# Loading and folding the projection weights later, one table level split between VectorE and ScalarE, and unread products on TensorE

## The chip, the cores and the metric

One Trainium2 chip, 8 cores, one program on all of them; each core works on one of eight sequences and no core talks to another. The time is device microseconds of the slowest core, median of several executions.

## What is computed

For each sequence of 256 tokens: token logits, a small tower over them, and a quantised feed-forward block, with the two results added to the stream. Cut to what matters here:

```python
# _L0_tok_ref: order 4, vocabulary 1024
logits = b
for k in range(4):
    logits = logits + Wt[k][x[..., k]]            # four gathered rows per token
h = logits
# _L0_attn_ref on the layer-normalised h
h1 = einsum('blv,dv->bld', _layernorm(h), Win) + bin
for l in range(4):
    y = silu(layernorm(h1, l1w, l1b))
    y = sconv(y, p, last)                         # p ** t filter, t = 0..L-1
    h1 = h1 + y * scl
    y = silu(layernorm(h1, l2w, l2b) @ w1.T + b1) @ w2.T + b2
    h1 = h1 + y
h = h + layernorm(h1, lnl_w, lnl_b) @ Wout.T + bout
h = h + ffn(_layernorm(h))                        # int8-like products, silu(gate) * up
```

## The kernel before, in words

A core's 256 tokens are two tiles (tile 0, tile 1) of 128 tokens, one token to a partition. The work of every engine is one list written by hand in program order; the engines meet only at semaphores.

**Start (L221 to L238, L281 to L290).** SP loads small constants, then the projection weights `win` (512 KB, L226, the fifth load of its queue), and, once `split_biases` (L838) is done, moves three bias rows. GpSimd gathers the four context rows of tile 0 with `gather(0, k)` (L256; each 128 rows of 4 KB, 512 KB), one behind the other, and issues `gather(1, k)` when gather `k` of tile 0 has landed. SP loads the layers' weights `w1`, `w2` behind `gathered[1][2]` and `gathered[1][3]`.

**TensorE's start (L629 onwards).** `tok_float_bias(0)` (L482) writes the bias row into banks 2 and 3 with a one-row product, nine small columns are spread to layer-norm weights (L642, 128x128 products, two instructions each), and `context(0, k)` (L489) adds contexts 0 to 2 of tile 0 to the same banks by products with the identity, in two halves of 512 columns. `win_total` (L497) multiplies the folded projection weights by minus ones, which gives the column sums of `win`. `embed_turn` (L507) transposes h, `project(0)` (L516) multiplies by `win`. Then `conv_bias`, `context(1, 0)`, `conv_turn(0, 0)` (L535), `seed(0)` and `tok_bias(1)`, `context(1, 1)`, and tile 1's `embed_turn` and `project`.

**VectorE's start (L1009 onwards).** Constants, `unit_phase`, `split_biases`, then a table of powers (`rot`, `rot_tmp`) that doubles at each of 7 levels: `double_products(level)` (`square_products` on four columns, and two large products, L865 and L866) and `double_sums(level)` (`square_sums`, L872 and L873). Levels 0 to 5 are done ahead of `embed_sum(0)`, and `fold_win` (L892, one `tensor_reduce` of 128x1024 to 128x128) stands ahead of level 5. Then `embed_sum(0)` (L887: each half of gathered context 3 plus the bank that holds the other contexts), `wide_stats` (L898), `aggregate` (L908), `double_products(6)`, `tower_input(0)` (L926 and L930: waits for `projected`, `sums_copied` and the mean), `conv_stats`, `aggregate`, `conv_centred`, `conv_norm` (L919), `double_sums(6)`, the signal `rot_ready`, `add_contexts(1, 2)` (L879), `embed_sum(1)` and `conv_scan(0, 0)` (L943 to L967).

**ScalarE's start (L361 onwards).** Three loads, small activations, the four `diag` products (L375), the layer-norm weight copies (L380), the copy of the column sums (L383, signals `sums_copied`), `embed(0)` (L335) and so on. GpSimd makes every 1/sqrt (L265) and `conv_sine` (L269, waits for `rot_ready` the first time).

**Steady part.** Four layers for two tiles in slots, one tile a step behind the other; then the head, the two quantised products for each tile, and the output. Weights of the last part are loaded by GpSimd in the first steady slot. None of it is touched by the change.

Of the kernel before, what the change touches and what calls it, by code (L numbers as in the profile page):

```python
# [9 lines left out]
ALU = mybir.AluOpType  # L10
ACT = mybir.ActivationFunctionType
# [6 lines left out]
P = 128  # L18
# [14 lines left out]
def tower_kernel(nc, d, out):  # L33
    ORDER, ROWS, V = d["tok_table"].shape
    TILES = d["tok_rows"].shape[1] // ORDER
    KV = V // P
# [25 lines left out]
    with ctx:  # L62
        def sb(name, shape, dt=F32):
            return ctx.enter_context(nc.sbuf_tensor(name, shape, dt))
# [18 lines left out]

        tok_row = sb("tok_row", [1, V])
        ones_row = sb("ones_row", [1, P])
        win_folded = sb("win_folded", [P, C])
        bin_all = sb("bin_all", [P, C])
        win = sb("win", [P, KV, C])
        w1 = sb("w1", [P, LAYERS, FF])
# [55 lines left out]
        BANK_TURN1, BANK_TURN3 = 2, 3  # L145
        BANK_IDLE = 0
        BANK_W1 = 4
        BANK_SUMS = 0
        PAIR_FIRST = (2, 4)
        PAIR_EMBED = 6  # L150

# [23 lines left out]

        once = """loaded_ids loaded_row loaded_cols loaded_ident loaded_spread loaded_win loaded_wout loaded_lnl
        loaded_ffn loaded_wg loaded_wu loaded_wd consts_ready zeros_ready const_pool prep_step root_step
        size_ready radius_ready diag_ready spread_split bias_moved ones_ready folded rot_ready win_summed
        sums_copied lnw_turned lnw_copied carry_ready carry_step""".split()
        each = """first_done added summed centred h0_turned x_copied projected hres_ready  # L180
        ln_stats ln_aggr ln_rstd norm1_done norm2_done turn1_done y_done cy_done sy_done ur_done ui_done
# [10 lines left out]
        def s(name, t=None):  # L192
            return S[name] if t is None else S[name, t]
# [26 lines left out]
        @block.sync  # L220
        def _(sp):  # L221
            sp.dma_start(tok_rows[:, :], d["tok_rows"]).then_inc(s("loaded_ids"), 16)
            sp.dma_start(ident[:, :], d["ident"]).then_inc(s("loaded_ident"), 16)
            sp.dma_start(lnl[:, :], d["lnl"]).then_inc(s("loaded_lnl"), 16)
            sp.dma_start(bin_all[:, :], spread_rows("bin", C)).then_inc(s("loaded_win"), 16)
            sp.dma_start(win[:, :, :], d["win"]).then_inc(s("loaded_win"), 16)  # L226

            sp.wait_ge(s("spread_split"), 1)
            sp.wait_ge(s("zeros_ready"), 2)
            for n in range(BIAS_PARTS):  # L230
                sp.dma_start(bias_rows[n:n + 1, :], spread_parts[:, n, :]).then_inc(s("bias_moved"), 16)
            sp.wait_ge(gathered[1][2], 16)
            for l in range(LAYERS):
                if l == 1:
                    sp.wait_ge(gathered[1][3], 16)
                sp.dma_start(w1[:, l, :], d["w1"][:, l, :]).then_inc(loaded_layer[l], 16)
                sp.dma_start(w2[:, l, :, :], d["w2"][:, l, :, :]).then_inc(loaded_layer[l], 16)
            sp.dma_start(wout[:, :], d["wout"]).then_inc(s("loaded_wout"), 16)  # L238
            for dst, name, n in ffn_loads:
                sp.dma_start(dst[:, :], spread_rows(name, n)).then_inc(s("loaded_ffn"), 16)  # L240
            for t in TILE:
                for h in range(2):
                    sp.wait_ge(s("oo_done", t), h + 1) if h < POOL_HALVES[t] \
                        else sp.wait_ge(s("o2_done", t), h - POOL_HALVES[t] + 1)
                    sp.dma_start(out[t * P:(t + 1) * P, h * HALF:(h + 1) * HALF], half(oo[t][:, :], h))\
                        .then_inc(s("stored", t), 16)
            for t in TILE:
                sp.wait_ge(s("stored", t), 32)
# [79 lines left out]
        def _(act):  # L328
            a = nc.scalar

            def embed(t):

                for h in range(2):
                    act.wait_ge(s("h0_turned", t), h + 1)
                    a.copy(half(x_t[:, t, :], h), psum[:, PAIR_EMBED + h, :]).then_inc(s("x_copied", t), 1)  # L335
# [42 lines left out]
            for k, (bank, _, at, n) in enumerate(weight_groups):  # L378
                act.wait_ge(s("lnw_turned"), k + 1)
                last = a.copy(ln_w[:, at:at + n, :], psum[:, bank, 0:n * C].rearrange("p (n c) -> p n c", n=n))  # L380
                last.then_inc(s("lnw_copied"), 1)
            act.wait_ge(s("win_summed"), 1)
            a.copy(win_sums[:, :], psum[:, BANK_SUMS, 0:C]).then_inc(s("sums_copied"), 1)  # L383
            embed(0)
            conv_silu(0, 0)
            embed(1)
            mlp_input(0, 0)
# [80 lines left out]
        def _(pe):  # L468
# [9 lines left out]
            def tok_float_bias(t):  # L478
                pe.wait_ge(s("ones_ready"), 1)
                pe.wait_ge(s("loaded_row"), 16)  # L480
                for h in range(2):
                    t_.matmul(psum[:, PAIR_FIRST[t] + h, :], ones_row[:, :], half(tok_row[:, :], h), start=True,  # L482
                              stop=False, skip_group_check=True)

            def context(t, k, start=False, stop=False):

                pe.wait_ge(gathered[t][k], 16)
                for h in range(2):
                    last = t_.matmul(psum[:, PAIR_FIRST[t] + h, :], ident[:, :], half(part[t][k][:, :], h),  # L489
                                     start=start, stop=stop, skip_group_check=True)  # L490
                    if stop:
                        last.then_inc(s("first_done", t), 1)

            def win_total():

                pe.wait_ge(s("folded"), 1)
                t_.matmul(psum[:, BANK_SUMS, 0:C], minus_ones[:, :], win_folded[:, :], start=True, stop=True)\  # L497
                    .then_inc(s("win_summed"), 1)

            def embed_turn(t, h):  # L500
# [10 lines left out]
            def project(t):  # L511

                for h in range(2):
                    pe.wait_ge(s("x_copied", t), h + 1)
                    for k in range(h * KV // 2, (h + 1) * KV // 2):
                        last = t_.matmul(residual(t), x_t[:, t, k * P:(k + 1) * P], win[:, k, :], start=(k == 0),  # L516
                                         stop=(k == KV - 1))
                last.then_inc(s("projected", t), 1)
# [75 lines left out]
            def slot(c, m, c_first):  # L594
# [21 lines left out]
                if m:  # L616
                    mlp_down(*m, 1)

            def output_seed(t, q):

                h, cut = q // 2, HALF // 2
                bank, at = psum[:, PAIR_H1[t] + h, :], ROW_BOUT + h * HALF
                if q % 2 == 0:
                    t_.matmul(bank, bias_ones[:, :], bias_rows[:, at:at + HALF], start=True, stop=False,
                              skip_group_check=True)
                t_.matmul(bank[:, q % 2 * cut:(q % 2 + 1) * cut], ident[:, :], h0[:, t, q * cut:(q + 1) * cut],
                          start=False, stop=False, skip_group_check=True)

            tok_float_bias(0)  # L629
            def keep_warm(n):  # L630

                for _ in range(n):
                    t_.matmul(psum[:, BANK_IDLE, :], wg[:, 0, 0:P], wg[:, 0, :], start=True, stop=True,
                              skip_group_check=True)
# [5 lines left out]
            for bank, src, _, n in weight_groups:  # L640
                for l in range(n):
                    last = t_.matmul(psum[:, bank, l * C:(l + 1) * C], src[:, l:l + 1].to_broadcast([P, P]),  # L642
                                     ident[:, :], start=(l == 0), stop=(l == n - 1), skip_group_check=True)
                last.then_inc(s("lnw_turned"), 1)
            context(0, 0)
            context(0, 1)
            context(0, 2, stop=True)
            win_total()
            pe.wait_ge(s("lnw_copied"), 3)
            for h in range(2):  # L650
                embed_turn(0, h)
            pe.wait_ge(s("loaded_win"), 32)
            pe.wait_ge(s("sums_copied"), 1)
            project(0)
            conv_bias(0, 0)
            context(1, 0, start=True)
            conv_turn(0, 0)
# [2 lines left out]
            context(1, 1, stop=True)  # L660
            for h in range(2):
                embed_turn(1, h)
            project(1)
            pe.wait_ge(s("diag_ready"), 1)
            conv_add(0, 0)
# [114 lines left out]
        def _(dve):  # L780
# [9 lines left out]
            def settled():  # L790

                dve.wait_ge(s("prep_step"), steps[0])
# [96 lines left out]

            def fold_win():  # L890
                dve.wait_ge(s("loaded_win"), 32)
                v.tensor_reduce(win_folded[:, :], win[:, :, :].rearrange("p k c -> p c k"), mybir.AxisListType.X,  # L892
                                ALU.add).then_inc(s("folded"), 1)

            def wide_stats(t, h):

# [127 lines left out]
            split_biases()  # L1024
            unit_phase_end()
            for level in range(DOUBLINGS - 1):
                if level == DOUBLINGS - 2:
                    fold_win()
                double_products(level)
                double_sums(level)  # L1030
            embed_sum(0)
            wide_stats(0, 0)
            wide_stats(0, 1)
            aggregate(0, LN_EMBED, 2)
            double_products(DOUBLINGS - 1)
            tower_input(0)
            conv_stats(0, 0)
            aggregate(0, ln_conv(0), 1)
            dve.wait_ge(s("lnw_copied"), 3)
            conv_centred(0, 0)  # L1040
            conv_norm(0, 0)
            double_sums(DOUBLINGS - 1)
            settled()
            dve.sem_inc(s("rot_ready"), 1)
            add_contexts(1, 2)
# [230 lines left out]
```

## Time and profile before

| | us |
|---|---|
| median of 3 runs | 110.8 (110.76 to 111.85) |
| profiled execution | 110.71 |
| span of its slowest core (core 6) | 108.6 |
| spans of the 8 cores | 106.8 to 108.6 |

Busy shares of core 6: TensorE 81%, VectorE 77%, ScalarE 34%, GpSimd 31%. The span of a core runs from its first to its last instruction, and the profiled execution's own time is 2.1 us more than the longest span. In the timelines, consecutive instructions of the same kind stand as one row: start, busy time, and the count behind x. A float32 product counts as two TensorE instructions. TensorE's instructions overlap, so the start of the next row, and not the sum of busy times, tells how long a row held the engine. The column of the granted clock only knows changes within the record, and so shows 1.00 ahead of the first one; in the first microseconds the clock is read from the spacing of the products.

### The profile page before, as it was taken

What the parts mean: (1) busy time and instruction counts of PE and PEld (TensorE: products, weight loads), DVE (VectorE), ACT (ScalarE), POOL (GpSimd) and SP (SyncE); (2) the same over time, 40 slices, a digit from 0 to 9 for tenths busy, and PEclk for the clock granted to TensorE, in tenths of its full rate; (3) what the DMA queues carried; (4) which work ended last, traced back from release to release, by engine and by line L of the source; (5) the groups of instructions that cost most, each with busy time, mean ns of one, the idle gap of its engine ahead of it and who ended that gap; (6) DMA issues with size and microseconds to landing.
All of it is one profiled execution on the core that took longest, in us unless ns stands there. A gap on an engine that the chain in (4) does not pass through costs nothing.

```text
span 108.6 us, 1517 instructions; the slowest of 8 cores (106.8 to 108.6 us)
## 1 busy us (share of the span) xinstructions
PE 87.5 (81%) x496; PEld 58.8 (54%) x496; DVE 83.8 (77%) x295; ACT 37.3 (34%) x79; POOL 31.4 (29%) x51
## 2 busy tenths in 40 slices
PE   0099999989798988898989898999887859838730
PEld 0037845745595767786868686867534325313300
DVE  5789996989987568657867696725899997999490
ACT  1455400501400304031312223112845999652300
POOL 4670633221024238423241514212206000000800
PEclk9999999999999999999999999999999999997699
DMA  3479999868999997899999900000000000000045
GB/s 33 125 187 256 311 313 278 288 174 201 223 104 261 350 318 235 139 151 184 175 166 175 166 12 0 6 0 0 0 0 0 0 0 0 0 0 9 12 181 193
DMA packets 5770, 14.20 MB, mean 131 GB/s; under 512 B 1537, under 2 KB 1793, under 8 KB 5378
## 3 DMA queue, kind: packets, MB, share of 16 engines
q0 software_dynamic: 1584, 7.34, 31.0%
q1 hardware_dynamic: 3888, 6.72, 22.1%
q10 hardware_dynamic: 290, 0.04, 0.5%
q8 instruction: 4, 0.07, 0.2%
q14 instruction: 4, 0.03, 0.1%
HBM read 16.17 MB, written 1.05 MB: 158 GB/s over the span
## 4 chain that ended last, share of the span: by engine, by line
PE 41%; DVE 35%; ACT 10%; issue 4%; DMA 3%; POOL 3%; ACTq 1%; DVEq 1%
PE psum L535 6%; PE psum L489 5%; PE psum L730 5%; PE psum L553 4%; PE psum L642 4%; PE psum L694 4%; DVE ur L950 4%; PE psum L482 3%; DVE st_row L903 3%; DMA tok_row<-in_rows 3%; DVE mv L908 3%; POOL rs L265 3%; DVE ui L953 2%; DVE amax L1098 2%; DVE rdiag L919 2%
## 5 line engine op out<-in xcount | busy, mean ns | idle before, releaser
L265 POOL TENSOR_TENSOR rs<-mv,half_exp 128x1 f32<-128x1 f32 x22 | 13.2, 609 | 36.9 <-DVE mv L908 36.9
L535 PE MATMUL psum<-rdiag,n 128*128 128x128 f32 x36 | 8.5, 323 | 3.5 <-DVE rdiag L919 3.2
L589 PE MATMUL psum<-w,hid 128*128 128x128 f32 x64 | 10.2, 287 | 0.0
L256 POOL DMA_INDIRECT part<-in_tok_table,tok_rows x8 | 7.8, 974 | 7.8 <-DMA part<-in_tok_table,tok_rows 5.2
L489 PE MATMUL psum<-part,ident 128*128 128x512 f32 x20 | 9.5, 614 | 0.0
L343 ACT COPY z<-psum 128x128 f32<-128x128 f32 x8 | 2.1, 265 | 21.0 <-PE psum L535 21.0
L576 PE MATMUL psum<-z,w 128*128 128x128 f32 x64 | 9.0, 284 | 0.4 <-ACT z L343 0.4
L535 PEld LDWEIGHTS psum<-rdiag,n 128*128 128x128 f32 x36 | 5.3, 188 | 7.4 <-DVE rdiag L919 7.4
L589 PEld LDWEIGHTS psum<-w,hid 128*128 128x128 f32 x64 | 8.2, 191 | 1.4 <-ACT hid L348 1.4
L576 PEld LDWEIGHTS psum<-z,w 128*128 128x128 f32 x64 | 7.8, 191 | 1.2 <-ACT z L343 0.5
L903 DVE BATCH_NORM_STATS2 st_row<-psum 128x6 f32<-128x128 f32 x16 | 4.7, 296 | 4.7 <-PE psum L589 2.6
L482 PE MATMUL psum<-tok_row,ones_row 1*128 1x512 f32 x4 | 3.7, 1085 | 5.3 <-DMA tok_row<-in_rows 5.3
L348 ACT ACTIVATE hid<-psum 128x256 f32<-128x256 f32 x16 | 6.1, 384 | 5.2 <-PE psum L576 4.7
L314 POOL TENSOR_TENSOR part<-part,h 128x512 f32<-128x512 f32 x2 | 2.5, 1268 | 17.1 <-DVE part L1155 17.1
L269 POOL TENSOR_TENSOR sy<-y,rot 128x128 f32<-128x128 f32 x8 | 4.4, 547 | 9.6 <-ACT y L339 8.3
L943 DVE TENSOR_TENSOR cy<-y,rot 128x128 f32<-128x128 f32 x8 | 2.3, 292 | 5.7 <-ACT y L339 5.7
L489 PEld LDWEIGHTS psum<-part,ident 128*128 128x128 f32 x20 | 3.9, 205 | 3.8 <-issue 3.6
L730 PE MATMUL psum<-wd,qi_t 128*128 128x512 bf16 x16 | 4.9, 461 | 1.1 <-ACT qi_t L428 1.1
L339 ACT ACTIVATE y<-psum 128x128 f32<-128x128 f32 x8 | 2.2, 277 | 9.9 <-PE psum L535 9.9
L919 DVE TENSOR_SCALAR rdiag<-ident,rs 128x128 f32<-128x128 f32 x18 | 5.0, 283 | 0.7 <-POOL rs L265 0.7
L530 PE MATMUL psum<-cols,ident 128*128 128x128 f32 x32 | 5.5, 288 | 0.0
L412 ACT ACTIVATE part<-part,small,qr 128x1024 f32<-128x1024 f32 x4 | 5.0, 1242 | 1.4 <-DVE qr L1108 1.4
(161 smaller groups left out, 196.9 us busy)
## 6 DMA issues: line engine op xcount, KB each, us to landing
w<-in_w SPq DMA_DIRECT2D x8, 256.0 KB, 5.6
wg<-in_wg POOLq DMA_DIRECT2D x1, 1024.0 KB, 9.8
wu<-in_wu POOLq DMA_DIRECT2D x1, 1024.0 KB, 16.5
wd<-in_wd POOLq DMA_DIRECT2D x1, 1024.0 KB, 21.3
out<-part SPq DMA_DIRECT2D x4, 256.0 KB, 2.1
win<-in_win SPq DMA_DIRECT2D x1, 512.0 KB
wout<-in_wout SPq DMA_DIRECT2D x1, 512.0 KB, 12.6
inv_g<-in_inv_gate SPq DMA_DIRECT2D x1, 512.0 KB, 11.3
```

Source lines behind the costliest of these rows:

```text
L256: g.indirect_dma_start(part[t][k][:, :], None, d["tok_table"].rearrange("k r v -> (k r) v"), bass.IndirectOffsetOnAxis(ap=tok_rows[:, t * ...
L265: g.tensor_tensor(rs[:, t, :], mv[:, t, 1:2], half_exp[:, 0:1], ALU.pow).then_inc(s("ln_rstd", t), 1)
L348: a.activation(hid[:, t, h * 2 * P:(h + 1) * 2 * P], psum[:, BANK_W1 + h, 0:2 * P], ACT.Silu).then_inc(s("hid_done", t), 1)
L482: t_.matmul(psum[:, PAIR_FIRST[t] + h, :], ones_row[:, :], half(tok_row[:, :], h), start=True, stop=False, skip_group_check=True)
L489: last = t_.matmul(psum[:, PAIR_FIRST[t] + h, :], ident[:, :], half(part[t][k][:, :], h), start=start, stop=stop, skip_group_check=True)
L530: t_.matmul(psum[:, bank, 0:P], ident[:, :], bias.to_broadcast([P, P]), start=True, stop=False, skip_group_check=True)
L535: return t_.matmul(psum[:, bank, 0:P], src[:, t, :], rdiag[:, t, :], start=False, stop=True, skip_group_check=True)
L576: last = t_.matmul(psum[:, BANK_W1 + k // 2, k % 2 * P:(k % 2 + 1) * P], w1[:, l, k * P:(k + 1) * P], z[:, t, :], start=False, stop=True, ...
L589: last = t_.matmul(residual(t), hid[:, t, k * P:(k + 1) * P], w2[:, l, k, :], start=False, stop=(l == LAYERS - 1 and k == KF - 1), skip_gr ...
L730: last = t_.matmul(psum[:, PAIR_DOWN[t] + h, :], qi_t[:, t, k * P:(k + 1) * P], wd[:, k, h * HALF:(h + 1) * HALF], start=(k == 0), stop=(k ...
L903: v.bn_stats(st_row[:, t, 0:2, :], src).then_inc(s("ln_stats", t), 1)
L919: ts(rdiag[:, t, :], ident[:, :], rs[:, t, :], None, ALU.mult).then_inc(s(done, t), 1)
```

## The change

What it does:

- The load of `win` moves on SP's queue from its fifth place to behind the bias rows and behind a wait for `gathered[0][1]` (the gather of context 1 of tile 0, its second, has landed).
- `fold_win` is three additions of halves (4x128, 2x128, 128 columns) in place of one `tensor_reduce`, and moves on VectorE from ahead of table level 5 to behind `aggregate(0, LN_EMBED, 2)`. `win_total` on TensorE moves from ahead of `embed_turn(0)` to behind `project(0)`, its bank from 0 to 1, and the copy of the sums on ScalarE from ahead of `embed(0)` to behind it. TensorE's wait for `sums_copied` moves from `project(0)` to `project(1)`.
- The two large products of the last table level (level 6) go to ScalarE: eight activations with a scale column (4 layers x 2). VectorE signals `half_tables`, does `square_products(6)` itself ahead of `embed_sum(0)`, and waits for `table_products` ahead of `double_sums(6)`, which now stands ahead of `tower_input(0)`.
- TensorE issues nine float32 128x128 products of minus ones with minus ones ahead of `tok_float_bias(0)`, and four more between the weight columns (L642) and `context(0, 0)`. They go to bank 0, and nothing reads them.

```diff
 sync
-            sp.dma_start(win[:, :, :], d["win"]).then_inc(s("loaded_win"), 16)
             sp.wait_ge(s("spread_split"), 1)
             sp.wait_ge(s("zeros_ready"), 2)
             for n in range(BIAS_PARTS):
                 sp.dma_start(bias_rows[n:n + 1, :], spread_parts[:, n, :]).then_inc(s("bias_moved"), 16)
+            sp.wait_ge(gathered[0][1], 16)
+            sp.dma_start(win[:, :, :], d["win"]).then_inc(s("loaded_win"), 16)
             sp.wait_ge(gathered[1][2], 16)
 scalar
+            act.wait_ge(s("half_tables"), 1)
+            n, level = 1 << DOUBLINGS - 1, DOUBLINGS - 1
+            for l in range(LAYERS):
+                c_re, c_im = (powers[:, level, m, l:l + 1] for m in range(2))
+                a.activation(rot[:, :, l, n:2 * n], rot[:, :, l, 0:n], ACT.Copy, scale=c_re)
+                last = a.activation(rot_tmp[:, :, l, 0:n], rot[:, :, l, 0:n], ACT.Copy, scale=c_im)
+            last.then_inc(s("table_products"), 1)
+            embed(0)
             act.wait_ge(s("win_summed"), 1)
             a.copy(win_sums[:, :], psum[:, BANK_SUMS, 0:C]).then_inc(s("sums_copied"), 1)
-            embed(0)
 tensor
-                pe.wait_ge(s("folded"), 1)
-                t_.matmul(psum[:, BANK_SUMS, 0:C], minus_ones[:, :], win_folded[:, :], start=True, stop=True)\
+                pe.wait_ge(s("folded"), 3)
+                t_.matmul(psum[:, BANK_SUMS, 0:C], minus_ones[:, :], win_folds[:, 0, :], start=True, stop=True)\
+            def keep_warm_early(n):
+                for _ in range(n):
+                    t_.matmul(psum[:, BANK_IDLE, 0:P], minus_ones[:, :], minus_ones[:, :], start=True, stop=True,
+                              skip_group_check=True)
+            pe.wait_ge(s("consts_ready"), 1)
+            keep_warm_early(9)
             tok_float_bias(0)
...
+            keep_warm_early(4)
             context(0, 0)
             context(0, 1)
             context(0, 2, stop=True)
-            win_total()
             pe.wait_ge(s("lnw_copied"), 3)
             for h in range(2):
                 embed_turn(0, h)
             pe.wait_ge(s("loaded_win"), 32)
-            pe.wait_ge(s("sums_copied"), 1)
             project(0)
+            win_total()
...
+            pe.wait_ge(s("sums_copied"), 1)
             project(1)
 vector
-                v.tensor_reduce(win_folded[:, :], win[:, :, :].rearrange("p k c -> p c k"), mybir.AxisListType.X,
-                                ALU.add).then_inc(s("folded"), 1)
+                src, n = win, KV // 2
+                for step in range(3):
+                    if step:
+                        dve.wait_ge(s("folded"), step)
+                    tt(win_folds[:, 0:n, :], src[:, 0:n, :], src[:, n:2 * n, :], ALU.add).then_inc(s("folded"), 1)
+                    src, n = win_folds, n // 2
...
             for level in range(DOUBLINGS - 1):
-                if level == DOUBLINGS - 2:
-                    fold_win()
                 double_products(level)
                 double_sums(level)
+            settled()
+            dve.sem_inc(s("half_tables"), 1)
+            square_products(DOUBLINGS - 1)
             embed_sum(0)
             wide_stats(0, 0)
             wide_stats(0, 1)
             aggregate(0, LN_EMBED, 2)
-            double_products(DOUBLINGS - 1)
+            fold_win()
+            dve.wait_ge(s("table_products"), 1)
+            double_sums(DOUBLINGS - 1)
             tower_input(0)
             conv_stats(0, 0)
             aggregate(0, ln_conv(0), 1)
             dve.wait_ge(s("lnw_copied"), 3)
             conv_centred(0, 0)
             conv_norm(0, 0)
-            double_sums(DOUBLINGS - 1)
             settled()
             dve.sem_inc(s("rot_ready"), 1)
```

## Rows read from the trace of the kernel before

**Rows 1.** Spans and mean granted clock by core.
```profile
core 0: 108.6 us, clock 0.993
core 1: 108.6 us, clock 0.982
core 5: 106.8 us, clock 1.000
core 6: 108.6 us, clock 0.984
```

**Rows 2.** The chain that ended last, core 6: start, us, what.
```profile
13.15 5.55 PE psum L489 x12
...
18.72 0.70 DVE h L887
...
20.17 2.04 PE psum L516 x16
...
22.23 0.36 DVE hres L926
...
27.65 0.68 DVE h L887
...
34.79 0.30 DVE rdiag L919
...
35.97 0.30 DVE cy L943
```

**Rows 3.** Timeline of TensorE, core 6: start us, us, what.
```profile
5.27 3.75 PE L482 MATMUL psum<-tok_row,ones_row 1*128 1x512 f32 x4 [5.27 <-DMA tok_row<-in_rows]
8.95 3.78 PE L642 MATMUL psum<-ident,cols 128*128 128x128 f32 x16
...
12.95 5.74 PE L489 MATMUL psum<-part,ident 128*128 128x512 f32 x12
...
25.52 1.88 PE L489 MATMUL psum<-part,ident 128*128 128x512 f32 x4
```

**Rows 4.** Timeline of TensorE, core 0.
```profile
8.74 3.78 PE L642 MATMUL psum<-ident,cols 128*128 128x128 f32 x16
...
12.74 6.42 PE L489 MATMUL psum<-part,ident 128*128 128x512 f32 x12
```

**Rows 5.** Timeline of TensorE, core 5.
```profile
8.46 3.56 PE L642 MATMUL psum<-ident,cols 128*128 128x128 f32 x16
...
12.07 5.32 PE L489 MATMUL psum<-part,ident 128*128 128x512 f32 x12
```

**Rows 6.** Timeline of GpSimd, core 6: the gathers of tile 1.
```profile
11.06 0.94 POOL L256 DMA_INDIRECT part<-in_tok_table,tok_rows  x1 [2.66 <-DMA part<-in_tok_table,tok_rows]
...
16.46 0.94 POOL L256 DMA_INDIRECT part<-in_tok_table,tok_rows  x1 [0.64 <-DMA part<-in_tok_table,tok_rows]
```

**Rows 7.** Windows, core 6; last columns: granted clock, DMA share, GB/s.
```profile
5.00:6.00 1.00, 0.73 (x1) 0.50 (x2) 0.63 (x4) 0.88 (x2) 0.93 (x1) 1.00 0.92 367
...
15.00:16.00 1.00, 1.00 (x4) 0.43 (x3) 1.00 (x5) 0.00 (x0) 0.83 (x1) 1.00 0.97 339
```

**Rows 8.** Timeline of VectorE, core 6.
```profile
13.59 1.90 DVE L892 TENSOR_REDUCE win_folded<-win 128x128 f32<-128x1024 f32 x1
...
16.71 0.28 DVE L873 TENSOR_TENSOR rot<-rot,rot_tmp 128x128 f32<-128x128 f32 x1
...
20.64 0.22 DVE L908 BATCH_NORM_AGGREGATE mv<-st_wide 128x2 f32<-128x15 f32 x1
...
20.87 0.69 DVE L865 TENSOR_TENSOR rot<-rot,powers 128x512 f32<-128x512 f32 x1
...
24.88 0.42 DVE L873 TENSOR_TENSOR rot<-rot,rot_tmp 128x256 f32<-128x256 f32 x1
```

**Rows 9.** Groups by line and form, ScalarE, core 6, 0 to 30 us.
```profile
L375 ACT ACTIVATE diag<-ident,cols 128x128 f32<-128x128 f32 x4 | 1.3, 389 | 0.0
```

**Rows 10.** Timeline of VectorE, core 1: its `tower_input`.
```profile
21.67 0.35 DVE L926 SCALAR_TENSOR_TENSOR hres<-win_sums,mv,psum 128x128 f32<-128x128 f32 x1 [0.26 <-PE psum L516]
```

More of the change, by code:

```diff
@@ L85, in tower_kernel @@
         ones_row = sb("ones_row", [1, P])
-        win_folded = sb("win_folded", [P, C])
+        win_folds = sb("win_folds", [P, KV // 2, C])
         bin_all = sb("bin_all", [P, C])
@@ L147, in tower_kernel @@
         BANK_W1 = 4
-        BANK_SUMS = 0
+        BANK_SUMS = 1
         PAIR_FIRST = (2, 4)
@@ L177, in tower_kernel @@
         loaded_ffn loaded_wg loaded_wu loaded_wd consts_ready zeros_ready const_pool prep_step root_step
-        size_ready radius_ready diag_ready spread_split bias_moved ones_ready folded rot_ready win_summed
+        size_ready radius_ready diag_ready spread_split bias_moved ones_ready folded half_tables table_products rot_ready win_summed
         sums_copied lnw_turned lnw_copied carry_ready carry_step""".split()
```

## The prediction

> **What bounds the kernel now.** I read the cores first [rows 1]. The spans lie between 106.8 and 108.6 us, and the time is that of the slowest. Three cores at 108.6 get there in different ways: core 0 (clock 0.993) is late at the start, core 1 (0.982) is early there and loses time to a second fall of the clock near its end, core 6 has some of both. So a change at the start counts by what it does to the late cores, and also by what it does to a core like core 1.
>
> Then the chain of core 6 [rows 2]. Of the changed stretch it shows, in order: TensorE's context products (13.15, 5.55 us), the second half of `embed_sum(0)` on VectorE (18.72), the projection (20.17, 2.04 us), `tower_input(0)` at 22.23, and after that the norms and the second half of `embed_sum(1)` at 27.65. Everything behind hangs on that; no later part is touched. So the change has to be priced by the start of `tower_input(0)` (call it T, 22.23 on core 6) and by what hangs on T.
>
> Then TensorE alone. On core 6 [rows 3] it begins at 5.27 with the one-row products, takes 4.0 us for the 18 instructions of L642 (8.95 to the next row's 12.95) and 5.74 us for the contexts. It has no gap from 5.27 on, although the gather that L489 needs first had landed at 11.06, when the next gather was released [rows 6]. So on this core TensorE, not the DMA, sets when `embed_sum(0)` can end. Why it is late is the clock: the same 12 instructions of L489 take 6.42 us on core 0 [rows 4] and 5.32 us on core 5 [rows 5], where all 12 run at 2.4 GHz. 18 instructions of L642 at 128 columns should be half as long at 2.4 GHz; they took their full time on core 0 and 6, that is 1.2 GHz, and on core 5 the row of 16 is 3.56 against 3.78 us, so there the clock rose within its last two or so. On every core the one-row products (L482) ran, 3.75 us long, without a rise following from them.
>
> **The change, part by part.**
>
> *The nine unread products.* Nine float32 products of 128x128 are 18 instructions, the same form as the 18 of L642: 4.0 us at 1.2 GHz. They can start when minus ones is set, about 1.1 us, and end about 5.1 us, just ahead of the one-row products' 5.27 [rows 3]. So by themselves they cost nothing. What they may bring is the clock. Before, the full-height products had run 3.1 to 3.6 us when the clock rose on core 5 (8.46 to between the end of the row of 16 and 12.07), 4 to 5.3 us on core 6 (8.95 to within L489, which lost at most one instruction at the low clock), and about 6 us on core 0 (8.74; the row of L489 is 1.10 us over core 5's, that is 2.6 instructions at the low clock, 0.43 us more each). 4.0 us of such products is thus more than core 5 needed and less than cores 0 and 6 did. Behind them come 3.75 us of one-row products that brought no rise anywhere. I expect the rise to come early on some cores of the eight and not on others. On those without it, TensorE reaches L642 and the contexts when it does now.
>
> *The four further unread products.* 8 instructions ahead of `context(0, 0)`: 1.78 us at 1.2 GHz, 0.89 us at 2.4 GHz. On a core with an early rise they lie in the wait for the first gather and cost nothing. On one without, TensorE has no gap there [rows 3], and they stand on the path. If the clock rises behind them or within them, the low-clock time that they take is time in which contexts would otherwise have run at the low clock, so counted either way the contexts end 0.89 us later: +0.89 us.
>
> *Folding behind the statistics.* On core 6, from the start of `aggregate` to T is 22.23 - 20.64 = 1.59 us now [rows 2, 8], and what ends last there is the projection, with the table products (two of 0.69) beside it. After the change VectorE does, from 20.64: aggregate 0.23; three additions of 512, 256 and 128 columns, by rows of those sizes 0.69 + 0.42 + 0.28 [rows 8], with two waits on its own results of about 0.03: 1.45; then `double_sums(6)`: two small instructions (0.15) and two of 256 columns that overlap, up to 0.42 each, 0.75: 0.90; a wait 0.05. Sum 2.63 us. The other way to T, through `win_total`: folded at 1.68, then product, ScalarE's copy and back to VectorE. The row like it is rdiag, turn, silu, cy: 34.79 + 0.30 to 35.97 [rows 2], 0.88 us; 2.56 us. Both ways agree, and T comes 2.63 - 1.59 = 1.04 us later behind the aggregate. Bounds: 0.85 (on cores such as core 1, where the projection already sets T and the present distance is longer) and 1.3 (if the waits of 0.03 are 0.1 each).
>
> Does leaving `double_sums` out of the stretch behind `conv_norm` give the 0.90 back? No: the second half of `embed_sum(1)` starts at 27.65, behind `context(1, 1)` on TensorE, 25.52 + 1.88 = 27.40 [rows 2, 3], and that stands behind `conv_turn(0, 0)`, which needs T plus the same norms. VectorE had about 0.2 us of waiting there; it gets 1 us of it. Given back: 0; at most 0.1.
>
> *Level 6 on ScalarE.* Eight activations of 128 elements with a scale column, 0.39 us each by the four of L375 [rows 9], 3.1 us at most. They can start at about 15.3, when level 5 is done without the 1.90 us of the reduction in front of it [rows 8], and end by 18.4; VectorE wants them at 22.3. Cost 0. If that cover were gone (T before 18.4) it would be the difference; it isn't near.
>
> *VectorE ahead of `embed_sum(0)`.* It was through with level 5 at 16.99 (16.71 + 0.28) and is now at about 15.3 [rows 8]. This matters only on cores where contexts end early.
>
> *The load of `win`.* In [rows 7], 5 to 6 us, the DMA moved 367 GB/s, most of it `win`, ahead of the gathers. At 15 to 16 it is full with gathers, 339 GB/s. Moved behind the second gather, the 512 KB (0.524 MB) go into the full part: 0.524 / 0.339 = 1.55 us for what shares it. Against that, the first gather has the engines alone and may land up to 0.5 us earlier. Context 3 of tile 0 has landed by 16.46 now [rows 6]. Afterwards it lands between 15.9 (earlier, not delayed) and 17.5 (earlier and wholly delayed); I take 16.9, since the load is issued while contexts 2 and 3 are in flight and shares with both. Tile 1's gathers come up to 1.2 us later, by about 24, and `add_contexts` reads them at 25.5 or later, the layers' weights a little later still: 0.
>
> The Trainium skill, DMA: Bandwidth & Descriptors, Issuing engines are not separate DMA queues, says that transfers issued by different engines run on the same 16 engines and interleave, which speaks against a gain from moving this one. By its section Queues, rings and completion order an engine drains a packet of one queue before it turns to the next; by that rule context 3 would be wholly behind or wholly ahead of `win`, the two ends above. No run here shows yet which.
>
> *Sum for the late cores.* The clock does not rise early on the core that ends last: +0.89 (four products) + 1.04 (fold and sums ahead of T) = +1.93 us. The DMA doesn't enter, as contexts 2 and 3 are there when TensorE gets to them. 110.71 + 1.93 = 112.64, so 112.6 us. The profiled execution is 0.1 us below the median shown, 110.8.
>
> **The rivals.**
>
> *The early products raise the clock on all cores.* For it: 4.0 us is more than core 5's stretch, and the products follow each other without a gap. Against: core 6 and core 0 had such products for longer before the rise. Then L642 ends near 9, the contexts wait for the gathers, and context 3 at 16.9 sets the start: 16.9 + 0.1, first half 0.70, from the second half to the aggregate 20.64 - 18.72 = 1.92, together 19.62; T = 19.62 + 2.63 = 22.25. That is no change for core 6. Core 1 has T at 21.67 now [rows 10] and as long a span, so it becomes 0.58 later: 111.3 us. If context 3 lands at 17.5, T is 22.85 and the time 111.9.
>
> *The same, and `win` does not delay the gathers: not slower.* The place is the landing of context 3, the price 1 us against the rival above. If it lands at 15.9, T is 21.25, that is 0.98 earlier than on core 6 and 0.42 earlier than on core 1: 110.3 us, and down to 109.7 if the second fall of the clock spares the cores like core 1. It decides from context 3 landing earlier than 16.3. For it: the DMA moves only 0.524 MB more behind 10 us and starts the gathers without company. Against: [rows 7] show no room left at 15 us.
>
> *The unread products do nothing to any clock and the four cost less than 0.89,* because some cores wait for the gather anyway: +1.04 alone, 111.8 us. I count this with the forecast.
>
> **How the numbers follow.** Forecast 112.6, chance 0.45 (own range 111.7 to 113.4). Clock up everywhere and gathers delayed, 111.3: 0.30. Clock up and gathers not delayed, 110.3 or less: 0.22. Something not listed: 0.03. A measurement of this kernel tells about 1% (1.1 us) from no change. Faster by over 1% (under 109.7): only the far part of the third case, and what I may have priced too high, 0.12. Slower by over 1% (over 111.9): most of the first and the late end of the second, 0.47. Within 1%: 0.41. The range 110.0 to 113.4 leaves out about 0.1 at each side.
>
> **What would show it.** In the new profile: the row of L489 behind the four products on the slowest core. If it begins near 13.8 with no gap in front and ends near 19.4, the forecast's first term is right; if L642 ends near 9 and L489 waits for a DMA, it is wrong. The distance from the aggregate of `embed_sum(0)` to L926 should be 2.6 us; if it is under 2, the second term is wrong. The release of the gather of context 3 of tile 1 tells when context 3 of tile 0 landed: 16.9. ScalarE's eight activations should be over 3 us ahead of VectorE's `double_sums(6)`. The prediction is wrong if the slowest core has its clock up before L489, or if the stretch behind T shortens.

## The result and the profile after

Five runs of the changed kernel gave 111.64 to 113.95 us, median 113.32, against 110.76 us (110.39 to 111.85) for five runs of the kernel before. All ratios in this document leave out runs in the chip's slower state, in which as a rule one die (four cores) ends over 1% behind the other at a lower clock; three of these five are such runs, the profiled one of 113.8 us among them, so that the change's own ratio rests on the two others, 111.64 and 113.14 us. It is 1.0149, interval 1.0103 to 1.0195, about 1.6 us slower. From the profile below only what waits for what is taken, and how its cores compare with each other.

The cores first (span, mean granted clock), then the chain of core 6, which ended last:

```profile
core 0: 111.5 us, clock 0.954
core 1: 108.9 us, clock 0.998
core 2: 111.3 us, clock 0.954
core 3: 111.0 us, clock 0.965
core 4: 109.3 us, clock 0.997
core 5: 109.6 us, clock 1.000
core 6: 111.7 us, clock 0.966
core 7: 109.0 us, clock 0.980
```

```profile
11.15 10.05 DMA win<-in_win
...
21.25 2.88 PE psum L525 x16
...
24.94 0.36 DVE hres L947
```

In the chain before, the contexts on TensorE stood here [rows 2]. Now the chain of the slowest core is a DMA: `win`, issued at 11.15, lands 10.05 us later, and the projection (L525, L516 before) starts with it at 21.25, against 20.17. T, the start of `tower_input(0)` (L947, L926 before), is 24.94, against 22.23 [rows 2].

Where the 10.05 us go shows in what the two queues moved on core 6 in three stretches, 11.2 to 14.6, 14.6 to 18.0 and 18.0 to 21.3 us (q0 has GpSimd's gathers, q1 the loads of SP, here `win`; packets, MB, share of the 16 engines):

```profile
q0 software_dynamic: 249, 0.91, 91.5%
q1 hardware_dynamic: 358, 0.02, 8.4%
...
q0 software_dynamic: 179, 0.65, 60.8%
q1 hardware_dynamic: 138, 0.47, 42.6%
...
q0 software_dynamic: 273, 1.00, 90.8%
q1 hardware_dynamic: 22, 0.06, 6.7%
```

So for over 3 us next to nothing of `win` moves, while the gathers issued before it do; then 0.47 of its 0.52 MB come in 3.4 us; and about the last 0.06 MB take 3.3 us more beside 1.00 MB of tile 1's gathers.

TensorE of the same core:

```profile
9.21 1.06 PE L631 MATMUL psum<-minus_ones 128*128 128x128 f32 x8
10.11 3.60 PE L498 MATMUL psum<-part,ident 128*128 128x512 f32 x8
14.20 1.98 PE L498 MATMUL psum<-part,ident 128*128 128x512 f32 x4 [0.50 <-DMA part<-in_tok_table,tok_rows]
17.08 1.16 PE L516 MATMUL psum<-ident,h 128*128 128x128 f32 x8 [0.90 <-DVE h L904]
21.25 2.87 PE L525 MATMUL psum<-win,x_t 128*128 128x128 f32 x16 [3.00 <-DMA win<-in_win]
```

The nine products did raise its clock: the contexts (L498, L489 before) begin at 10.11 in place of 12.95 and all run at the short duration [rows 3]. The 2.8 us gained there are then lost in the wait of 3.00 us for `win`, and more than lost: the projection takes 2.87 us against 2.04 [rows 2], since the clock falls at about 22.3, a microsecond into it. The windows of the same core (busy by engine, last columns granted clock, DMA share, GB/s) show it; from 18 to 21 us TensorE was busy for 0.24 us:

```profile
18.00:21.00 3.00, 0.24 (x3) 0.00 (x1) 0.95 (x3) 1.44 (x4) 0.57 (x1) 1.00 0.99 317
...
22.40:25.60 3.20, 3.20 (x14) 2.70 (x13) 1.73 (x7) 0.27 (x1) 0.00 (x0) 0.50 0.41 113
```

Half of full speed is the 1.2 GHz level. The DMA share is 0.99 in the idle stretch: the engines are full, and mostly with gathers.

A core on which the nine products raised nothing, core 1: TensorE, then VectorE.

```profile
8.90 3.78 PE L658 MATMUL psum<-ident,cols 128*128 128x128 f32 x16
12.47 0.58 PE L658 MATMUL psum<-ident,lnl 128*128 128x128 f32 x2
12.88 1.06 PE L631 MATMUL psum<-minus_ones 128*128 128x128 f32 x8
13.78 5.32 PE L498 MATMUL psum<-part,ident 128*128 128x512 f32 x12
```

```profile
21.05 0.22 DVE L929 BATCH_NORM_AGGREGATE mv<-st_wide 128x2 f32<-128x15 f32 x1
21.19 0.63 DVE L913 TENSOR_TENSOR win_folds<-win 128x512 f32<-128x512 f32 x1
21.85 0.75 DVE L913 TENSOR_TENSOR win_folds<-win_folds 128x256 f32<-128x256 f32 x2
...
23.54 0.35 DVE L947 SCALAR_TENSOR_TENSOR hres<-win_sums,mv,psum 128x128 f32<-128x128 f32 x1
```

Here everything is as forecast for a late core: L658 (L642 before) at its full time, the four products from 12.88 to 13.78, 0.90 us, in front of contexts that no longer wait for anything, and 23.54 - 21.05 = 2.49 us from the aggregate to T, where core 6 had 1.59 [rows 2, 8]. On core 5 the four took 1.44 us (12.90 to 14.34), since the clock rose only within them. But core 1 ends at 108.9 us and is the fastest of the eight. So there are two kinds of core. Cores 1, 4 and 5 (clock 0.997 to 1.000, one rise and no second fall) had T at 23.54 to 24.11 and ended at 108.9 to 109.6. Cores 0, 2, 3, 6 and 7 had an early rise, waited 1.06 to 3.00 us for `win`, and lost the clock in the wait or up to 1.1 us behind it (at 19.4 to 22.3). Four of them had T at 24.94 to 25.28 and ended at 111.0 to 111.7; on core 7 `win` landed first, T was 23.58, and it ended at 109.0.

This is one execution. Of the two runs behind the ratio, that of 113.14 us also ended on cores with a low mean clock (0.953 and 0.969); that of 111.64 us ended on the cores with 0.998 to 1.000 (109.3 to 109.5 us), while those with 0.977 to 0.984 ended at 107.2 to 108.5. To go by the clocks, the wait for `win` set the time of the first and not that of the second.

### The profile page after: what moved, and what is told of

Same layout as the page of the kernel before. It is cut to its first block, busy times and chain, and to the rows that moved or that the text cites. A ratio compares the mean times of both kernels' runs of the same rounds, so it can differ in the third digit from the quotient of the medians.

```text
span 111.7 us, 1580 instructions; the slowest of 8 cores (108.9 to 111.7 us)
## 1 busy us (share of the span) xinstructions
PE 90.8 (81%) x522; PEld 62.3 (56%) x522; DVE 82.2 (74%) x295; ACT 39.5 (35%) x87; POOL 31.1 (28%) x51
## 4 chain that ended last, share of the span: by engine, by line
DVE 31%; PE 31%; DMA 16%; ACT 10%; issue 5%; POOL 4%; DVEq 1%; POOLq 0%
DMA win<-in_win 9%; PE psum L544 7%; DMA part<-in_tok_table,tok_rows 6%; PE psum L747 5%; PE psum L562 4%; PE psum L711 4%; DVE ur L971 3%; DVE st_row L924 3%; DVE mv L929 3%; PE psum L525 3%; POOL rs L266 3%; DVE ui L974 2%; DVE amax L1121 2%; DVE rdiag L940 2%; ACT xb L410 2%
## 5 line engine op out<-in xcount | busy, mean ns | idle before, releaser
L498 PE MATMUL psum<-part,ident 128*128 128x512 f32 x20 | 9.8, 623 | 0.5 <-DMA part<-in_tok_table,tok_rows 0.5
L525 PE MATMUL psum<-win,x_t 128*128 128x128 f32 x32 | 4.9, 315 | 3.0 <-DMA win<-in_win 3.0
L498 PEld LDWEIGHTS psum<-part,ident 128*128 128x128 f32 x20 | 3.9, 206 | 4.6 <-issue 2.9
L747 PE MATMUL psum<-wd,qi_t 128*128 128x512 bf16 x16 | 5.4, 502 | 1.1 <-ACT qi_t L437 1.1
L525 PEld LDWEIGHTS psum<-win,x_t 128*128 128x128 f32 x32 | 4.4, 221 | 3.4 <-DMA win<-in_win 3.2
L631 PE MATMUL psum<-minus_ones 128*128 128x128 f32 x26 | 5.3, 382 | 1.1 <-DVE minus_ones L1030 1.1
```

Source lines behind the costliest of these rows:

```text
L747: last = t_.matmul(psum[:, PAIR_DOWN[t] + h, :], qi_t[:, t, k * P:(k + 1) * P], wd[:, k, h * HALF:(h + 1) * HALF], start=(k == 0), stop=(k ...
```

## The experiments

The theory: the late load of `win` costs most of the change, as the projection waits for it and TensorE loses its clock in the wait; beside it stand the two terms of the forecast, fold and sums ahead of T, and the four unread products. The rival: the forecast's own picture, in which cores without an early rise end last and `win` doesn't enter. Ten kernels were run, each beside the kernel before on the same chip. Ratios are to it, with their interval.

**a1_no_unread**: the changed kernel without the thirteen unread products.

```diff
-            keep_warm_early(9)
             tok_float_bias(0)
...
-            keep_warm_early(4)
             context(0, 0)
```

> The changed kernel without the nine and the four unread products. Theory (the wait for win): in the changed kernel the cores that end last are those whose clock rose early; their projection waits for win until 19.3 to 21.2 us, and their clock falls in that wait. Without the unread products no core's clock is up before about 12 us, all cores reach the projection near 20 us, win has landed or nearly so, and the clock does not fall at 19 to 22 us: spans 107.5 to 109.7, time about 111.5, 1 to 2 us less than the changed kernel. Rival (win's landing alone costs the time, whatever the clock does): the time stays at that of the changed kernel, 112.5 to 113.5, with T (start of tower_input) at 24.9 on the last core.

Measured: 112.21 us, ratio 1.012 (1.0078 to 1.0163). Less than the changed kernel by 1.1 us between the medians, near the low end of what the theory gave, and 0.7 above its 111.5; the two ratios' intervals overlap, so this run alone decides nothing. `win` is still the cause on the last core (0, 110.8 us), with T at 25.36, near the rival's 24.9:

```profile
25.36 0.35 DVE L945 SCALAR_TENSOR_TENSOR hres<-win_sums,mv,psum 128x128 f32<-128x128 f32 x1 [2.04 <-PE psum L525]
```

Its clock rose by 11.2 without any unread product, its projection waited 2.61 us for `win`, and its clock fell at 21.4, just behind the wait. The theory had that wrong: the wait for `win` does not need the unread products. Four of eight cores waited for `win` here (1.07 to 2.61 us), and the clock fell on one of them; in the changed kernel five waited, and it fell on all five.

**a2_win_early**: the changed kernel with the load back in its place.

```diff
             sp.dma_start(bin_all[:, :], spread_rows("bin", C)).then_inc(s("loaded_win"), 16)
+            sp.dma_start(win[:, :, :], d["win"]).then_inc(s("loaded_win"), 16)
...
-            sp.wait_ge(gathered[0][1], 16)
-            sp.dma_start(win[:, :, :], d["win"]).then_inc(s("loaded_win"), 16)
```

> The changed kernel with the load of win back in its place of before. Theory (the wait for win): the projection waits for nothing but ScalarE's copy on the cores with an early rise, T comes there at the aggregate plus 2.5 us, near 21.5, and the late cores stay at 23.5 to 24.1 and end last: time 111.3 to 111.8. Rival (the early rise itself costs, by an idle TensorE): the clock still falls near 20 us on the cores with the early rise and they still end last, 112.5 or more.

Measured: 111.58 us, ratio 1.0072 (1.0044 to 1.01). The theory holds. No projection waits for `win`, no clock falls near 20 us, and the order of the cores turns round: five of the six with an early rise now end first (106.6 to 108.0 us, T 21.05 to 21.67), and cores 4 and 6, without it, end last (109.1 and 109.0, T 23.82 and 23.55). Core 7 is the exception: an early rise, but its first gather held TensorE 2.28 us, to 12.64; T 23.23, 109.0 us. So the late load costs 1.0149 against 1.0072 by the middle of the intervals, some 0.9 us of the change's 1.6. The intervals just don't overlap, but the first rests on two runs, and the lower of these, 111.64 us, is no more than this kernel's: that the late load holds the last core is shown, its price is not known well.

**a3_moves_only**: as a2, and without the unread products (the diffs of a1 and a2 together); what is left is folding, sums and table level.

> The changed kernel with win early and without the unread products: only the folding, the sums and the table level are moved. By the term of the prediction (aggregate to T 2.5 us in place of 1.6) it is 0.9 us slower than before where TensorE sets the start, 0.6 to 0.9 in all: 111.3 to 111.7. Rival (the moves cost nothing and only win and the unread products do): 110.8, no difference.

Measured: 111.69 us, ratio 1.0104 (1.007 to 1.0137), 1.15 us. The interval is 0.8 to 1.5 us, so the theory's 0.6 to 0.9 is its lower end or less, and the moves are not free. On its core 1:

```profile
20.43 0.22 DVE L926 BATCH_NORM_AGGREGATE mv<-st_wide 128x2 f32<-128x15 f32 x1
...
22.93 0.35 DVE L944 SCALAR_TENSOR_TENSOR hres<-win_sums,mv,psum 128x128 f32<-128x128 f32 x1
```

2.50 us from aggregate to T again, with `win` early and no unread products. But set beside a2_win_early, which is this kernel and the thirteen unread products, those products cost nothing (111.58 against 111.69 us); the section on the prediction comes back to that.

**b2_four_only**: the kernel before with the four products alone.

```diff
                 last.then_inc(s("lnw_turned"), 1)
+            keep_warm_early(4)
             context(0, 0)
```

> The kernel before with the four unread products between the weight columns and context 0, and nothing else. By the term of the prediction: the contexts end 0.86 to 0.89 us later on every core where TensorE has no gap there, so the time is 111.5 to 111.8. Rival (the products are hidden in the wait for the gather or bring the clock up earlier, and give back what they take): 110.9, no difference.

Measured: 112.12 us, ratio 1.011 (1.008 to 1.014), 1.2 us, above the expected 111.8; the term of the prediction was 0.89, and it is the lower end of the interval. On the slowest core the four stand in full in front of the contexts, about half of them still at the low clock, 1.41 us from their start to that of the contexts:

```profile
13.13 1.58 PE L632 MATMUL psum<-minus_ones 128*128 128x128 f32 x8
14.54 5.32 PE L489 MATMUL psum<-part,ident 128*128 128x512 f32 x12
```

**b1_nine_only**: the kernel before with the nine products alone.

```diff
+            pe.wait_ge(s("consts_ready"), 1)
+            keep_warm_early(9)
             tok_float_bias(0)
```

> The kernel before with the nine unread products alone. Theory: on some cores the clock rises at 4 to 6 us and their contexts wait for the gathers, on the others it rises where it did before and nothing changes; the time is that of the slowest core, so 110.3 to 110.8, no difference. With win loaded early there is no long wait of TensorE and the clock should not fall near 20 us. Rival (the early rise costs later): 111.5 or more with a clock that falls between 17 and 25 us on the cores with the early rise.

Measured: 111.28 us, ratio 1.0052 (1.0014 to 1.0089), 0.6 us slower where the theory had no difference. On four of eight cores the clock rose at 3.9 to 5.6 us, but on three of these it fell again at 7.3 to 8.0, behind the one-row products. The other four rose at 13 to 14 as before, and they end last (108.6 to 109.0). The nine products make no core faster that counts. And they are not free on the others: there the one-row products start at 5.19 to 5.31 us on every core, where before they started at 3.47 to 5.27.

**c2_turned_only**: the kernel before with the one-row products behind the weight columns.

```diff
-            tok_float_bias(0)
...
                 last.then_inc(s("lnw_turned"), 1)
+            tok_float_bias(0)
             context(0, 0)
```

> The kernel before with the weight columns ahead of the one-row products and no unread product. Theory: full-height products run from 5.2 to 9.3, then 3.75 us of one-row products that bring no rise; the clock rises on some cores near 9 and on the others behind the contexts' start, at 15 or later: a time between 110.8 and 112. Rival (one-row products keep a run of activity going): the clock is up by 12 on all cores, 110.3 or less.

Measured: 112.1 us, ratio 1.0108 (1.0073 to 1.0144). As the theory had it, and against the rival: the full-height products run before the one-row ones, on five cores the clock is up by 8.3 to 10.6 (on some of them within the first of the one-row instructions), and on cores 1, 2 and 7 it comes only at 17 to 18, within the contexts:

```profile
9.20 3.78 PE L482 MATMUL psum<-tok_row,ones_row 1*128 1x512 f32 x4
12.90 7.77 PE L489 MATMUL psum<-part,ident 128*128 128x512 f32 x12
```

7.77 us for what takes 5.32 at full clock, on core 7, 109.7 us.

**c1_nine_turned**: nine products and that order together.

> The kernel before with the nine unread products and, behind them, the weight columns (128x128) ahead of the one-row products. Theory (the early rise is missed by chance because the one-row products cut the run of full-height products): full-height products now run without a break from 1.1 us to about 8, so the clock is up before 9 us on all eight cores, contexts wait for the gathers, T comes at 21.0 to 21.7 on all cores, time 109.6 to 110.5, 0.5 to 1 us less than before. Rival (what an early rise gives is lost again, as the time is set by the cores whose clock falls near 98 us): 110.8, no difference.

Measured: median 111.22 us over 12 runs, five of which took 111.6 to 113.6 us; the ratio, from the seven others, is 0.9944 (0.9894 to 0.9995). The first half of the theory holds: the clock is up by about 6 us on seven cores, and by 11 on core 6, where the weight columns waited 0.88 us for a load. The second half does not: on four of these it fell again at 11.5 to 12.5, behind the one-row products and a wait for the first gather, and the contexts ran their first part at the low clock. T is 21.0 to 22.3, not 21.0 to 21.7.

**c3_nine_turned_adds**: as c1, and the reduction in its old place replaced by the three additions.

> As c1_nine_turned, and the folding done in its place of before by the three additions (about 1.4 us against 1.9). Theory: with the clock up everywhere VectorE's 16.99 us sets embed_sum(0), and it comes 0.3 to 0.5 us earlier: 109.2 to 110.1. Rival (the gather of context 3, landing near 16.3, sets it): the same time as c1_nine_turned within 0.2 us.

Measured: 112.36 us over 6 runs (110.31 to 113.58), too far apart for a ratio. Its `embed_sum(0)` came at 16.34 to 17.96 by core, within the spread of c1 (16.75 to 18.00), so it tells nothing apart; inconclusive.

**e1_nine_turned_five**: c1 and five more unread products behind the one-row ones.

```diff
             tok_float_bias(0)
+            keep_warm_early(5)
             context(0, 0)
```

> c1_nine_turned with five more unread products between the one-row products and context 0, where TensorE waited 0.7 to 1.5 us for the gather. Theory (in c1_nine_turned the clock was up by 6 us on seven cores and fell again at 11.5 to 12.5 on four of them, since TensorE had had the one-row products and a wait behind it): with that wait filled the clock stays up on most cores, embed_sum(0) comes at 16.8 to 17.3 on all, T at 21.0 to 21.6, time 109.7 to 110.3. Rival (the one-row products alone make it fall): clocks still fall near 12 us on three or more cores, those cores end 0.5 us later than in c1_nine_turned, 110.8 to 111.3.

Measured: median 110.68 us over 12 runs, beside 110.79 for the kernel before; seven of them took 109.96 to 110.7 us and give a ratio of 0.9946 (0.9921 to 0.9971), 0.6 us faster, and the five others took 112.5 to 115.0 us. Half of the theory: the clock was up on all eight cores by 6.1 us, but it fell again near 11 on four of them, so the five did not hold it. Yet the four ended at 107.4 to 107.9 us, among the earlier ones, against the rival. By the trace, what is gained is that no core stands at the low clock from its first product to 12 or 14 us. Its good runs are, with those of c1_nine_turned, the shortest of the study, but it isn't a safe gain: runs whose last core had a mean clock of 0.935 to 0.954 came in 5 of 12 here and in b1_nine_only, 4 of 12 in c1_nine_turned and 4 of 6 in c3_nine_turned_adds, all with the nine products, and in none of the 25 of a1_no_unread, a3_moves_only, b2_four_only and c2_turned_only. They came in none of 7 of a2_win_early either, so whether the nine products cause them is open.

**d1_win_alone**: the changed kernel, and tile 1's gathers issued only when `win` has landed.

```diff
             for k in range(ORDER):
                 pool.wait_ge(gathered[0][k], 16)
+                if k == 0:
+                    pool.wait_ge(s("loaded_win"), 32)
                 gather(1, k)
```

> The changed kernel, and tile 1's four gathers are issued only when win has landed. Theory (win lands at 19 to 21 us because it shares the DMA with tile 1's gathers that are queued ahead of its end): win lands at 15 to 17 us, no projection of tile 0 waits for it and no clock falls near 20 us; what the later tile 1 gathers cost instead shows at add_contexts, 1 us or more. Rival (win lands late because it is issued at 11 us, whatever else moves): it still lands at 18 us or later.

Measured: 115.09 us, ratio 1.0378 (1.0323 to 1.0432). `win` lands at 17.3 to 18.0 us on the eight cores, as the release of the next gather tells, for example on core 2:

```profile
17.53 0.94 POOL L257 DMA_INDIRECT part<-in_tok_table,tok_rows  x1 [9.24 <-DMA win<-in_win]
```

That is between the two: 2 to 3 us earlier than the 19.3 to 21.2 of the cores that wait for it in the changed kernel, so sharing with tile 1's gathers is part of it, and still later than the 15 to 17 expected, so issuing at 11 us behind tile 0's gathers is the larger part. No projection of tile 0 waits for `win`, and no clock falls near 20 us, as the theory had it. What it costs instead is that `add_contexts` waits 2.88 us for tile 1's last gather and starts at 29.96, on core 0:

```profile
29.96 1.23 DVE L898 TENSOR_TENSOR part<-part,part 128x1024 f32<-128x1024 f32 x1 [2.88 <-DMA part<-in_tok_table,tok_rows]
```

Core 5, which ends with core 0 at 113.1 us, waits 3.78 us there. On core 0 T itself came late as well (24.84), behind a late copy of the column sums that this study does not explain.

## Why the prediction came out as it did

Direction and size held (112.6 forecast; 1.0149 times 110.8 is 112.4, and the median of 113.3 is just inside the range), but the size held by luck: the forecast's own two terms together cost 0.8 us and not 1.93 (a2_win_early), and the late `win`, which it set at nothing, made up for the rest. By the prediction's own sign ("wrong if the slowest core has its clock up before L489") its picture failed in the profiled run.

*The nine products at 0.* Not quite. They were priced against core 6, whose one-row products started at 5.27 anyway; other cores had started them from 3.47 on, and with the nine all late cores start at 5.19. Alone they measured 0.6 us (0.2 to 1.0).

*The four products, +0.89.* Held on the late cores: 0.90 us on core 1, and 1.44 on core 5, whose clock rose within them and spared its contexts that time; alone 1.1% (0.8 to 1.4), where 0.89 us is 0.8%.

*Fold and sums ahead of T, +1.04.* Held, a little too high: 2.49 to 2.50 us from aggregate to T on the three late cores against 1.58 to 1.59, +0.91; alone 1.0% (0.7 to 1.4). The three additions took 1.42 us against 1.45 in the sum, and began 0.14 behind the start of the aggregate and not 0.23. Level 6 at 0 held too: on core 1 ScalarE was done by 17.72 and VectorE began `double_sums(6)` at 22.52.

*An early rise on some cores and not on others.* Held: five of eight. On four of the five the rise came within the first of the four one-row instructions, right behind 4.1 us of the nine; none came in the other three, here or in b1_nine_only and c2_turned_only. So that one-row products bring no rise held, and more: behind them the clock fell on three cores of b1_nine_only.

*The core that ends last is one without an early rise.* This is the step that failed. In the profiled run those cores were three of the four that ended first; in the run of 111.64 us, to go by the clocks, they ended last. The forecast priced the late `win` only by what it does to the gathers and never asked when `win` itself lands. It landed 10.05 us after its issue and held the projection for up to 3.00 us. The prediction said of the DMA "doesn't enter"; it was in the chain of the last core, in front of T. In a2_win_early, where `win` is early, the forecast's picture fits seven of the eight cores, and there the ratio is 1.0072.

*Context 3 lands at 16.9, `win` being between it and the engines.* Failed: it had landed by 15.78 on core 6, when GpSimd released the last gather, earlier than the early end of the range (15.9). The gathers gave nothing up for `win`; `win` waited for them. The first gather gained much more than the "up to 0.5 us" of the prediction: it had landed by 8.82 in place of 11.06 on core 6. The Trainium skill, DMA: Bandwidth & Descriptors, section Queues, rings and completion order, says that an engine drains a packet of one queue before it turns to the next. Of the two ends that the prediction drew from that, the trace shows the early one, with the delay on `win`'s side.

*The rivals.* "The clock rises on all cores" came true on five and gave them T at 23.58 to 25.28, not 22.25, for the same reason as above.

*Where the terms do not add.* 0.9 and 0.9 us on a late core, from a slowest span of 108.6, should give 110.4; the late cores ended at 108.9 to 109.6. None of the three had the second fall of the clock near 98 us that cores 1, 2, 4 and 6 had before (clock 0.982 to 0.984 there, 0.997 to 1.000 now). What that fall costs is what a core's span has behind T: in the traces of before, the changed kernel, a2_win_early and a3_moves_only it is 85.3 to 85.9 us on the cores without a fall between 97 and 105 us and 86.2 to 86.9 on those with one, about 1 us more. The slowest core of before (core 6, T 22.23) has it; the late cores of the changed kernel (T 23.54 to 24.11) don't. Cores 0, 2 and 6 of the changed kernel have it again, near 101 us; core 3, without it, ends at 111.0 by its T of 25.28 alone. In b2_four_only the two last cores had it (0.984, 0.982) and ended at 109.6 and 110.3. It is also why the parts measured alone add to more than the whole: 1.0104 for the moves and 1.011 for the four products, but 1.0072 for a2_win_early, which has both and the nine. The last core of a3_moves_only has the fall, that of a2_win_early, 0.9 us later at T, does not. So a shift of the whole work by 1 to 2 us seems to move cores into or out of that fall. This was read from these traces and not tried by itself.

## What to carry to other kernels

When a load is moved behind others on full DMA engines, ask first when the moved load itself lands and who reads it first, and only then what it does to the others: here it took 10 us to land, and of the 2 us that the first gather gained the last one, which TensorE's late cores did not wait for anyway, kept 0.7. When all cores must end, price a change for each kind of core and take the worst; what makes half of them 2.8 us earlier at one point is worth nothing if it sends them into the next wait. Before an effect of 1 us is put down to one term, look whether the rest of the span is the same: here a fall of the clock 75 us further on came or went with it and was worth as much. Unread products to raise a clock are worth placing only where the engine would wait on every core: nine at the start alone did not pay (ratio 1.0052), four in front of the contexts cost 0.9 us or more wherever the clock had not come early.

## What the hardware did that was not expected

The clock that rose at 3.9 to 5.6 us fell again at 7.3 to 8.0 on three cores of b1_nine_only, although TensorE had work: the one-row products and the first weight columns (on core 6 with a gap of 0.59 us in front of them). These three were the cores whose clock had risen earliest, by 4.6 us; that of the fourth rose after 5.2 us, within its first one-row product, and stayed up. And on core 0 of the changed kernel, behind an idle wait of 2.44 us for `win`, the granted clock stayed at the 1.2 GHz level over the whole of 22.4 to 25.6, in which TensorE was busy all of the time:

```profile
22.40:25.60 3.20, 3.20 (x14) 2.90 (x14) 0.83 (x4) 0.27 (x1) 0.00 (x0) 0.50 0.51 143
```
